# A Vision Tower's Attention Stage: Opening in Quarters, Closing Moved Into the Preparation of the Next Stage

### Which function is being tuned?

```python
h = _L0_tok_ref(x, ...)                              # [128, 64, 64]
h = h + _L0_attn_ref(_layernorm(h, axis=-1))
h = h + _L0_ffn_ref(_layernorm(h, axis=-1), ...)

def _layernorm(x, axis=-1, eps=1e-05):
    m, v = mean(x), var(x)
    return (x - m) / sqrt(v + eps)

def _L0_attn_ref(feats):
    f = l2norm(feats.reshape(B * N, C))              # x / max(|x|, 1e-12), 8192 rows of 64
    attn = softmax(f @ f.T, axis=-1)
    return l2norm(f * 0.8 + (attn @ f) * 0.2)

def _L0_ffn_ref(x, Wq_pk, pk_keys, Wq, keys_table, values_table, Wo):
    q = x @ Wq * 64 ** -0.5                          # 8 heads of 64
    scores, ind = product_keys(x, Wq_pk, pk_keys)    # 16 of 4096 rows for each head
    k, v = scores @ keys_table[ind], scores @ values_table[ind]
    return (causal_softmax(q @ k.T) @ v) @ Wo
```

### What does the change do?

Opening. `y` is loaded, centred, squared, summed, scaled and split in four pieces of 16 rows for each partition. The layer norm's factor and the unit length's become one: the centred row is multiplied by min(sum of squares ** -0.5, a constant). The squares and the upper halves are made by ScalarE. TensorE transposes each tile twice, into both halves of a PSUM pair; ScalarE copies `ft` and the lower half of `fts`, VectorE the upper half of `fts`.

Closing. `ident`, `y`, `f2` and `dens` are now kept on chip past the attention's block, and the closing on VectorE is made in the block of `ffn_prepare`, beside the folding of the tables. GpSimd issues the store of `att` and the load of its other layout. The folded tables have two buffers, ScalarE issues their stores, and SyncE loads the next raw table when the transposes of one have read it. `xt` is stored in four pieces.

Start of `ffn_pass`. The first table, `both` and the first `x` are loaded ahead of `out`, and `out` has a semaphore of its own that the first additions wait for.

```diff
+                for k in range(4):
+                    sp.dma_start(rows(y, k), rows(T["tok_rows"], k)).then_inc(tok_in[k], 16)
+                sp.dma_start(ident[:, :], T["k_ident"]).then_inc(ident_in, 16)
...
-                layer_norm_rows(None, pool, m, y[:, :, :], y, sums, tmp, step, rooted, consts)
+                pool.memset(power[:, :], -0.5).then_inc(filled, 1)
+                pool.wait_ge(filled, 1)
+                for k in range(4):
+                    pool.wait_ge(summed_sq, k + 1)
+                    pool.tensor_tensor(few(2, k), few(1, k), power[:, :], ALU.pow).then_inc(rooted, 1)
...
-                taken[0] = layer_norm_rows(dve, None, m, y[:, :, :], y[:, :, :], sums, tmp, step, rooted, consts)
...
-                lengths(y[:, :, :])
-                inverse(2)
-                then(dve.tensor_tensor(y[:, :, :], y[:, :, :], wide(sums[:, 5, :]), ALU.mult))
-                then(dve.tensor_copy(f2[:, :, 0, :], y[:, :, :]))
-                then(dve.tensor_tensor(f2[:, :, 1, :], y[:, :, :], f2[:, :, 0, :].bitcast(F32), ALU.subtract))
...
+                def centre(k):
+                    dve.wait_ge(tok_in[k], 16)
+                    dve.tensor_reduce(few(0, k), rows(y, k), AX.X, ALU.add).then_inc(averaged, 1)
+                    dve.wait_ge(averaged, 2 * k + 1)
+                    dve.tensor_scalar(few(0, k), few(0, k), 1.0 / W, None, ALU.mult).then_inc(averaged, 1)
+                    dve.wait_ge(averaged, 2 * k + 2)
+                    dve.tensor_tensor(rows(y, k), rows(y, k), wide(few(0, k)), ALU.subtract).then_inc(centred, 1)
+
+                def sum_squares(k):
+                    dve.wait_ge(squared, k + 1)
+                    dve.tensor_reduce(few(1, k), p[:, k, :].rearrange("p (h w) -> p h w", w=W), AX.X, ALU.add).then_inc(summed_sq, 1)
+
+                def unit_length(k):
+
+                    dve.wait_ge(rooted, k + 1)
+                    dve.tensor_scalar(few(2, k), few(2, k), 1e12 * EPS ** -0.5, None, ALU.min).then_inc(capped, 1)
+                    dve.wait_ge(capped, k + 1)
+                    dve.wait_ge(centred, k + 1)
+                    dve.tensor_tensor(rows(y, k), rows(y, k), wide(few(2, k)), ALU.mult).then_inc(unit_made, 1)
+
+                def lower_half(k):
+                    dve.wait_ge(hi_made, k + 1)
+                    dve.tensor_tensor(rows(f2[:, :, 1, :], k), rows(y, k), rows(f2[:, :, 0, :], k).bitcast(F32), ALU.subtract).then_inc(halves_made, 1)
+
+                centre(0)
+                centre(1)
+                sum_squares(0)
+                centre(2)
+                sum_squares(1)
+                centre(3)
+                sum_squares(2)
+                unit_length(0)
+                sum_squares(3)
+                unit_length(1)
+                lower_half(0)
+                unit_length(2)
+                lower_half(1)
+                unit_length(3)
+                lower_half(2)
+                lower_half(3)
...
-                    dve.tensor_copy(out[0], turn).then_inc(turn_copied, 1)
-                    dve.tensor_copy(out[1][0:W, :], turn[W:2 * W, :]).then_inc(turn_copied, 1)
-                    dve.tensor_copy(out[1][W:2 * W, :], turn[0:W, :]).then_inc(turn_copied, 1)
-                dve.wait_ge(turn_copied, 3 * H // 4)
+                    dve.wait_ge(turned, 2 * b + 2)
+                    dve.tensor_copy(fts[W:2 * W, 4 * b:4 * b + 4, :].rearrange("p t n -> p (t n)"), score[b % 2][0:W, 1, :]).then_inc(turned_dve, 1)
+                dve.wait_ge(turned_act, H // 2)
...
-                then(dve.tensor_reduce(sums[:, 1, :], dens[:, :, :], AX.X, ALU.add))
-                then(dve.reciprocal(sums[:, 0, :], sums[:, 1, :]))
-                then(dve.tensor_scalar(sums[:, 1, :], sums[:, 0, :], 0.2, None, ALU.mult))
-                then(dve.tensor_tensor(o[:, :, :], o[:, :, :], wide(sums[:, 1, :]), ALU.mult))
-                for part in range(2):
-                    then(dve.scalar_tensor_tensor(out=o[:, :, :], in0=f2[:, :, part, :].bitcast(F32), scalar=0.8, in1=o[:, :, :],
-                                                  op0=ALU.mult, op1=ALU.add))
-                lengths(o[:, :, :])
-                inverse(3)
-                then(dve.tensor_tensor(o[:, :, :], o[:, :, :], wide(sums[:, 5, :]), ALU.mult))
-                dve.wait_ge(loaded_in, 48)
-                then(dve.tensor_tensor(tmp, tmp, o[:, :, :], ALU.add))
...
+                def square(k):
+                    act.wait_ge(centred, k + 1)
+                    act.activation(p[:, k, :], flat(rows(y, k)), ACT.Square).then_inc(squared, 1)
+
+                def upper_half(k):
+                    act.wait_ge(unit_made, k + 1)
+                    act.activation(rows(f2[:, :, 0, :], k), rows(y, k), ACT.Copy).then_inc(hi_made, 1)
+
+                for k in range(4):
+                    square(k)
+                for k in range(4):
+                    upper_half(k)
+                for b in range(H // 4):
+                    act.wait_ge(turned, 2 * b + 1)
+                    turn = score[b % 2][:, 0, :]
+                    act.activation(ft[:, 4 * b:4 * b + 4, :].rearrange("p t n -> p (t n)"), turn, ACT.Copy).then_inc(turned_act, 1)
+                    act.activation(fts[0:W, 4 * b:4 * b + 4, :].rearrange("p t n -> p (t n)"), turn[W:2 * W, :], ACT.Copy).then_inc(turned_act, 1)
...
+                    pe.wait_ge(halves_made, b // 4 + 1)
                     if b >= 2:
-                        pe.wait_ge(turn_copied, 3 * b - 3)
-                    for d in range(4):
-                        mm = pe.transpose(score[b % 2][:, 0, 128 * d:128 * d + 128],
-                                          f2[:, 4 * b + d, :, :].rearrange("p c w -> p (c w)").bitcast(F32), ident[:, :])
-                    mm.then_inc(turned, 1)
-                pe.wait_ge(turn_copied, 3 * H // 4)
+                        pe.wait_ge(turned_act, 2 * b - 2)
+                        pe.wait_ge(turned_dve, b - 1)
+                    for side in range(2):
+                        for d in range(4):
+                            mm = pe.transpose(score[b % 2][:, side, 128 * d:128 * d + 128],
+                                              f2[:, 4 * b + d, :, :].rearrange("p c w -> p (c w)").bitcast(F32), ident[:, :])
+                        mm.then_inc(turned, 1)
...
 def ffn_prepare(nc, T, kept):
...
-        folded = m.sb("folded", [128, KCH, 2 * DIM])
+        folded = m.sb("folded", [128, 2, KCH, 2 * DIM])
...
-                sp.dma_start(h[:, :, :], T["att_tiles"]).then_inc(loaded_in, 16)
...
                 load_raw(0)
+                sp.dma_start(tok[:, :, :], T["tok_rows"]).then_inc(tok_in, 16)
                 load_raw(1)
                 sp.wait_ge(both_copied, 12)
                 sp.dma_start(T["both"], both[:, :, :, :].rearrange("d h v k -> d h (v k)")).then_inc(stored_out, 16)
-                for head in range(HEADS):
-                    sp.wait_ge(fold_copied, (head + 1) * GROUP)
-                    sp.dma_start(T["table_rows"][head], folded[:, :, :]).then_inc(fold_out, 16)
-                    if head + 2 < HEADS:
-                        load_raw(head + 2)
-                sp.wait_ge(copied, TT // 4)
-                sp.dma_start(T["xt"], xt[:, :, :]).then_inc(stored_out, 16)
-                sp.wait_ge(stored_out, 32)
-                sp.wait_ge(fold_out, HEADS * 16)
+                for head in range(HEADS - 2):
+                    sp.wait_ge(raw_turned, (head + 1) * GROUP)
+                    load_raw(head + 2)
+                for k in range(4):
+                    sp.wait_ge(copied, 4 * k + 4)
+                    sp.dma_start(T["xt"][:, TT // 4 * k:TT // 4 * k + TT // 4, :], xt[:, k % 2, :, :]).then_inc(xt_stored[k % 2], 16)
+                for k in range(2):
+                    sp.wait_ge(xt_stored[k], 32)
...
+                pool.wait_ge(blended, 8)
+                pool.tensor_tensor(weight[:, 2, :], weight[:, 1, :], consts[:, 1, :], ALU.pow).then_inc(lengthed, 1)
+                pool.wait_ge(blended, BLENDS)
+                pool.dma_start(T["att_rows"], tok[:, :, :]).then_inc(att_stored, 16)
+                pool.wait_ge(att_stored, 16)
+                pool.dma_start(h[:, :, :], T["att_tiles"]).then_inc(h_in, 16)
...
+                ops = [lambda: dve.tensor_reduce(weight[:, 0, :], dens[:, :, :], AX.X, ALU.add),
+                       lambda: dve.reciprocal(weight[:, 1, :], weight[:, 0, :]),
+                       lambda: dve.tensor_scalar(weight[:, 0, :], weight[:, 1, :], 0.2, None, ALU.mult),
+                       lambda: dve.tensor_tensor(o[:, :, :], o[:, :, :], wide(weight[:, 0, :]), ALU.mult),
+                       lambda: dve.scalar_tensor_tensor(out=o[:, :, :], in0=f2[:, :, 0, :].bitcast(F32), scalar=0.8, in1=o[:, :, :],
+                                                        op0=ALU.mult, op1=ALU.add),
+                       lambda: dve.scalar_tensor_tensor(out=o[:, :, :], in0=f2[:, :, 1, :].bitcast(F32), scalar=0.8, in1=o[:, :, :],
```

(148 more changed lines are left out.)

2 lines of the change are left out of this document (removed).

### What does the profiler show before the change?

One profiled execution on the slowest core, in us unless ns is written; L12 is line 12 of the kernel. 1 busy time (PEld: TensorE's weight loads), 2 busy tenths in 40 slices (PEclk: granted clock), 3 DMA queues, 4 the chain that ended last, 5 costly groups with the idle time before them and its releaser, 6 DMA issues. The chain is left out here.

```text
span 12325.2 us, 207585 instructions
## 1 busy us (share of the span) xinstructions
PE 11744.5 (95%) x63008; PEld 7365.8 (60%) x63008; DVE 9473.3 (77%) x22777; ACT 8497.3 (69%) x17701; POOL 4384.4 (36%) x3372
## 2 busy tenths in 40 slices
PE   9989999998998999996998599999999999999999
PEld 5557767776776444443886455555555555555555
DVE  7768877886887555556888388888888888888887
ACT  6647765774774666664997377777777777777776
POOL 9958876884884444442000011111111111111110
PEclk9999999998998999998999799999999999999999
DMA  3345545555655111110000500000000000000000
GB/s 111 111 145 174 178 159 179 183 169 170 184 169 173 49 49 49 46 45 14 1 0 7 161 7 8 14 8 14 8 14 8 14 8 14 8 14 8 7 8 12
DMA packets 752332, 831.69 MB, mean 67 GB/s; under 512 B 637648, under 2 KB 684496, under 8 KB 713808
## 3 DMA queue, kind: packets, MB, share of 16 engines
q1 hardware_dynamic: 744336, 781.00, 20.8%
q10 hardware_dynamic: 6912, 37.75, 0.8%
HBM read 449.17 MB, written 369.43 MB: 66 GB/s over the span
## 5 line engine op out<-in xcount | busy, mean ns | idle before, releaser
L2262 PE MATMUL ff_kvp<-ff_w,ff_table 128*128 128x512 f32 x8192 | 4220.2, 597 | 0.3 <-ACT ff_kvt L2149 0.2
L2183 ACT ACTIVATE ff_e<-ff_sump,ff_minus 128x512 f32<-128x512 f32 x4096 | 2813.1, 687 | 1268.0 <-PE ff_sump L2254 1255.4
L2099 DVE SCALAR_TENSOR_TENSOR ff_w<-ff_sump,ff_e 128x512 f32<-128x512 f32 x4096 | 2790.2, 685 | 652.1 <-ACT ff_e L2183 609.8
L2254 PE MATMUL ff_sump<-ff_zt,ff_pick 128*128 128x512 f32 x4096 | 3211.0, 784 | 2.4 <-DVE ff_w L2099 1.5
L682 POOL TENSOR_TENSOR p_rstd<-p_ssq,p_power 128x16 f32<-128x16 f32 x768 | 2222.6, 2900 | 533.2 <-DVE p_ssq L704 519.3
L2262 PEld LDWEIGHTS ff_kvp<-ff_w,ff_table 128*128 128x128 f32 x8192 | 1435.1, 190 | 715.1 <-issue 594.8
L2254 PEld LDWEIGHTS ff_sump<-ff_zt,ff_pick 128*128 128x128 f32 x4096 | 775.9, 189 | 1066.2 <-issue 746.9
L1005 POOL TENSOR_TENSOR p_rstd<-p_ssq,p_power 128x16 f32<-128x16 f32 x256 | 744.1, 2907 | 933.4 <-DVE p_ssq L1064 933.4
L834 PEld LDWEIGHTS p_acc<-p_wconv,p_hin 128*128 128x128 f32 x6144 | 753.0, 193 | 428.5 <-issue 428.3
L2017 POOL TENSOR_TENSOR ff_nthr<-ff_minus,ff_thr 128x1 f32<-128x1 f32 x512 | 96.8, 189 | 2424.6 <-DVE ff_thr L2090 2424.6
L834 PE MATMUL p_acc<-p_wconv,p_hin 128*128 128x128 f32 x6144 | 879.5, 287 | 0.0
(11 more groups left out here) (267 smaller groups left out, 22923.9 us busy)
## 6 DMA issues: line engine op xcount, KB each, us to landing
h_odd<-p_hout SPq DMA_DIRECT2D x64, 2048.0 KB, 6.4
p_hin<-h_odd SPq DMA_DIRECT2D x64, 2048.0 KB, 10.3
h_even<-p_hout SPq DMA_DIRECT2D x64, 2048.0 KB
p_hin<-h_even SPq DMA_DIRECT2D x64, 2048.0 KB, 9.3
spectrum_in<-p_xq SPq DMA_DIRECT2D x1024, 36.0 KB, 1.8
m_xi<-spectrum_in SPq DMA_DIRECT2D x48, 768.0 KB, 6.1
spectrum_out<-m_yo ACTq DMA_DIRECT2D x48, 768.0 KB, 5.3
p_yq<-spectrum_out SPq DMA_DIRECT2D x512, 72.0 KB, 8.4
```

Of the source, the lines that this page charges most:

```text
L2099: dve.scalar_tensor_tensor(out=w[:, c % 4, :], in0=sump[c % 3][:, :], scalar=0.0, in1=e[:, c % 4, :], op0=ALU.is_ge, op1=ALU.mult).then_in ...
L2183: act.activation(e[:, c % 4, :], sump[c % 3][:, :], ACT.Exp, bias=minus8[:, 0:1]).then_inc(exped, 1)
L2254: pe.matmul(sump[c % 3][:, :], pick[:, place % 2, c % 8, :], zt[:, b.parity, place, :], start=True, stop=True).then_inc(summed, 1)
L2262: pe.matmul(kvp[:, :], table[:, b.u, c, :], w[:, c % 4, :], start=(c == 0), stop=(c == KCH - 1)).then_inc(kv_made, 1)
```

### What were the times without the change?

| | value |
|---|---|
| time, median of 3 runs | 12321.87 us (12318.31 to 12328.34) |
| time of the profiled execution | 12327.04 us |
| its span | 12325.2 us |
| TensorE busy | 11744.5 us, 95% |
| VectorE busy | 9473.3 us, 77% |
| ScalarE busy | 8497.3 us, 69% |
| mean granted TensorE clock | 0.974 |

### What was predicted before the run?

TensorE was taken to bound the kernel almost everywhere but only to wait in the two changed stretches. Savings of 59 us (opening) and 120 us (closing to feed-forward) gave 12322 - 59 - 120 = 12143 us, range 12105 to 12185.

### What happened to the run time?

The kernel now needs 1.3% less time.

The changed kernel takes 12165.74 us (median of 4 runs, 12160.77 to 12180.08), the kernel before 12323.15 us (4 runs, 12318.31 to 12328.34). The ratio is 0.9874, with a 95% interval of 0.9859 to 0.9890. (The ratios in this document are taken over the single runs, and differ a little from the quotient of two medians.) 157 us are gone: the two stretches between passes take 163.6 us less, and the attention loop takes 7 us more.

What follows compares the result with a forecast made beforehand.

Steps and rivals of the forecast that it cites:

- The opening: Start of the attention pass: split whole about 28 us in, first scores after about 51 us instead of 110, saving 59.
- That closing and folding run side by side, and that VectorE's chain then ends last: Between attention loop and feed-forward: closing's 45 us and store vanish behind the folding; VectorE's chain ends last, some 140 us.
- The folding near 100 us: Preparation of the feed-forward tables: 64 steps at 1.3 us are 85 us, near 100 with starts and traffic.
- Storing and reloading `att` in 35 us: In VectorE's chain between closing and second layer norm: about 35 us to store and reload `att`.
- Transposes, store and barriers in 18 us: End of VectorE's chain, after layer norm: 15 us of transposes and store, plus barriers within the chain's 140 us.
- the start of the feed-forward pass in 15: After the preparation: the next pass's first matmul comes 15 us later instead of 27.7, no longer behind `out`.
- That the attention loop keeps its time: Attention loop between the two changed stretches: no change stated; the sum subtracts only 59 and 120 us.
- The way to the other side: GpSimd's reload of `att` in 8192 pieces, or crowded transfers, cost 200 us more: about 12350 us; slower given 0.01.

### Why was the prediction right, and where 23 us of it went?

The forecast was 12143 us, within 12105 to 12185; 12165.7 was measured. 157 us came off where 179 were forecast. All misses but 1 us lie on the same side, so no luck of cancelling errors is in the result.

**The main cause.** TensorE sets this kernel's time, and between two passes it stood idle while VectorE worked alone: 79.6 us in the opening, 67.9 us ahead of the folding (the multiplication of Wq and Wo into the tables). The change put that VectorE work into pieces, onto other engines, or beside the folding. With the new opening alone the kernel took 12275 us in place of 12319 (ratio 0.9962), and the opening went from 109.7 to 49.4 us in its trace; with the new closing, preparation and start of the feed-forward pass alone it took 12224 us (0.9916), and the stretch from the attention loop to the first feed-forward matmul went from 274.6 to 171.5 us. In the traces the two parts save 153.7 us together and the whole change 156.5.

Not all of the second part is overlap. In the kernel before the folding also waited 48.2 us, in seven waits, for the stores of its tables; with two buffers it does not. Had it kept these waits, it would have ended up to 48 us after the 117.7 us that it took, that is as late as 166 us, and been last instead of VectorE's chain at 132.7. So up to 33 of the 103 us hang on the second buffer. This is an estimate from these numbers: no run has the one without the other.

**The opening: right.** Forecast were a split whole after 28 us and first scores after 51, a saving of 59. Measured: 29 us, 49.5 us and 60.2. Both reasons held: VectorE makes five whole-tile passes instead of ten, with the powers (10.7 us each before) hidden behind them, and the last 14 groups of transposed tiles took 20 us, 1.24 us each by ScalarE's two copies once TensorE's granted clock was 1.00, and up to 1.7 us before that. Forecast were 1.3 to 1.8.

**That closing and folding run side by side, and that VectorE's chain then ends last: right.** TensorE waits 15.0 us for the second layer norm after its last folding matmul. Without the reload of `att` that layer norm ended 32 us earlier, but the stretch shrank by only 17.7 us, and the folding ended it. What hides is the folding behind the closing, though, and not the closing behind the folding, as the prediction put it first: the 44.8 us of closing and the store of `att` are terms of the chain that ends last.

**The folding near 100 us: mis-sized, at no cost.** It ended after 117.7 us, with 14.4 us of waits for raw tables among them. As it is not last, the sum did not suffer; but it leaves 15 us to be won on the other chain, and not 33.

**Storing and reloading `att` in 35 us: mis-sized.** It took 45.0 us. Nearly alone in the kernel before, the two had taken 6.3 and 12.3 us (a store of 2 MB and a load of 2 MB), so the forecast allowed 16 us for the crowd and the crowd took 26; beside the tables they took 12.9 and 31.8, with the 16 DMA engines 96 to 102% busy. With the tables of six heads not loaded, they took 25.4 us together on the same queue; issued by SyncE instead of GpSimd, with the tables as they were, 37.0. So some 20 of the 45 us are the crowding by the raw tables' loads. The 8 us that SyncE's issue saved are no sign of a slow queue: while SyncE's reload ran, the engines moved 7.6 MB in 22.5 us (336 GB/s), and while GpSimd's ran, 12 MB in 32 us (358 to 390 GB/s). A raw table stood behind SyncE's reload in the same queue and went out later, so fewer bytes passed meanwhile. The Trainium skill, "DMA: Bandwidth & Descriptors", section "Issuing engines are not separate DMA queues", says that transfers started by ScalarE, SyncE or GpSimd run on the same 16 DMA engines and interleave. This trace agrees: a third queue gave `att` no bandwidth of its own, as the 31.8 us against 12.3 show.

**Transposes, store and barriers in 18 us, the start of the feed-forward pass in 15: mis-sized.** They took 20.7 and 17.9 us. With the 10 us of the transfers of `att` and 1.4 us at the start, the stretch took 171.2 us where 155 were forecast: 16 of the missing 23 us.

**That the attention loop keeps its time: wrong.** This step was not written down at all; the sum assumed it. The loop took 953.0 us instead of 946.0. Ahead of the tile of queries lie a tile of sums and one of constants, which became smaller: 832 bytes in each partition instead of 2048. That moved the tiles of queries and probabilities from a multiple of 512 bytes to one of 64 (by the sizes of the tiles laid down ahead of them), and the loop's 4096 matmuls were on average 1.7 ns further apart. With 192 bytes of padding and nothing else changed, the loop took 945.1 us, in one run; with the new closing but the old tiles of sums, 945.8. These are 7 of the missing 23 us.

**The way to the other side**, a reload that would cost 200 us more because GpSimd issues it in 8192 pieces, did not come: it took 31.8 us, 19.5 more than before. The profile counts only 528 packets for it on GpSimd's queue (672 in all on that queue, 144 when the reload is left out).

### What carries over to other kernels?

When one engine sets the time, look for stretches between passes where it only waits, list what the others do there, and move that beside work that the first engine has anyway; here two such savings added up to within 3 us, since each took idle time from the same engine. Then look which chain ends last, as this says what is left to win: 15 us here, until the folding is last. Before forecasting the overlap of a transfer, look at how busy the DMA engines are where it will land: alone-times (12.3 us here) don't hold beside a stream that fills them (31.8 us). And after any change to a tile's size, compare the main loop's matmuls for a stretch of fixed length with those of before: here a shift of later tiles cost 7 us without any wait in the profile.

### What did the runs show that I had not expected?

With the tiles of queries and probabilities moved off a multiple of 512 bytes, TensorE's stream was slower: 1099 matmuls started in 250 us instead of 1108, at a granted clock of 1.00 in both, in five kernels with the moved tiles (953.0 to 954.8 us for the loop) against three with tiles at the old multiple (945.1 to 946.0). The kernel with padding moved the tile of queries and all that follows it together, so which of them matters (queries, probabilities, or their halves), whether TensorE's reads or the other engines' writes are slower there, and whether 128 or 256 bytes would do, stays open.

Giving the reload of `att` to SyncE made the closing's stretch 7.8 us shorter in its trace (163.4 against 171.2) while it made the folding 4.7 us longer: the two chains then ended within 2.1 us of each other, and to shorten one alone would win no more than that. The whole kernel's time, 12162 us against 12166, does not show it beyond its interval.
